# Closing stages of a two-layer perceiver block: place of the weight loads, of the convolution blocks and of a clearing

**Profiler page.** One profiled execution on the slowest core, in us unless ns is written; L12 is line 12 of the kernel. 1 busy time (PEld: TensorE's weight loads), 2 busy tenths in 40 slices (PEclk: granted clock), 3 DMA queues, 4 the chain that ended last, 5 costly groups with the idle time before them and its releaser, 6 DMA issues.

```text
span 1199.2 us, 30458 instructions
## 1 busy us (share of the span) xinstructions
PE 1105.2 (92%) x12991; PEld 734.1 (61%) x12991; DVE 719.8 (60%) x1357; ACT 714.8 (60%) x1387; POOL 209.0 (17%) x126
## 2 busy tenths in 40 slices
PE   7999999999999999617799999999999999999777
PEld 4456666666666666517697456666666666666565
DVE  3776666666666673588323686666666566664343
ACT  4477666677776668352212477667676676767331
POOL 1332122222221110000001331222212212210000
PEclk9999999999999999857999999999999999999899
DMA  9764444434434360530832954444344344350550
GB/s 206 166 147 115 111 124 125 117 97 105 124 105 106 86 198 3 198 120 1 313 100 49 214 127 122 124 124 103 103 114 118 101 109 125 91 157 3 197 181 5
DMA packets 82905, 144.93 MB, mean 121 GB/s; under 512 B 10056, under 2 KB 72400, under 8 KB 82256
## 3 DMA queue, kind: packets, MB, share of 16 engines
q1 hardware_dynamic: 81488, 142.06, 43.2%
q0 software_dynamic: 384, 0.79, 0.5%
q10 hardware_dynamic: 896, 0.12, 0.1%
HBM read 64.64 MB, written 0.15 MB: 54 GB/s over the span
## 4 chain that ended last, share of the span: by engine, by line
PE 66%; DVE 18%; ACT 8%; issue 3%; DMA 3%; SPq 1%; DVEq 0%; ACTq 0%
PE ring L587 35%; PE st L587 17%; PE ot L587 13%; DVE mpart L1325 8%; ACT work L1061 5%; DVE work L1349 1%; DVE work L1345 1%; DMA qst<-rowb 1%; DVE arena L1464 1%; ACT work L1067 1%; DMA arena<-arena 1%; SPq L407 1%; DMA arena<-rows 1%; DMA warena<-ctxT 0%; ACT arena L1096 0%
## 5 line engine op out<-in xcount | busy, mean ns | idle before, releaser
L1325 DVE TENSOR_REDUCE mpart<-ring 128x1 f32<-128x448 f32 x896 | 529.4, 620 | 292.6 <-PE ring L587 288.2
L1061 ACT ACTIVATE work<-st 128x512 f32<-128x512 f32 x784 | 407.3, 601 | 133.7 <-PE st L587 133.0
L587 PE MATMUL ring<-arena,qst 96*128 96x448 bf16 x896 | 284.6, 357 | 5.6 <-DVE mpart L1325 4.2
L587 PE MATMUL st<-qst,arena 97*128 97x128 bf16 x3136 | 240.4, 219 | 3.9 <-DMA qst<-rowb 3.9
L587 PEld LDWEIGHTS st<-qst,arena 97*128 97x128 bf16 x3136 | 205.9, 98 | 45.3 <-ACT work L1061 6.3
L587 PE MATMUL ot<-work,arena 128*17 128x128 f32 x6272 | 228.1, 275 | 3.6 <-issue 0.8
L587 PEld LDWEIGHTS ot<-work,arena 128*17 128x17 f32 x6272 | 144.9, 97 | 67.1 <-issue 30.4
L541 POOL TENSOR_TENSOR arena<-arena 128x896 f32<-128x896 f32 x52 | 98.2, 1888 | 348.7 <-ACT arena L1033 346.8
L587 PEld LDWEIGHTS ring<-arena,qst 96*128 96x128 bf16 x896 | 79.9, 97 | 114.2 <-issue 77.0
L548 POOL TENSOR_TENSOR arena<-arena 128x896 bf16<-128x896 f32 x52 | 98.3, 1890 | 275.8 <-ACT arena L1037 275.4
L587 PE MATMUL ring<-wkv,warena 128*128 128x256 f32 (+1 forms) x616 | 124.9, 400 | 3.0
(11 more groups left out here) (285 smaller groups left out, 776.5 us busy)
## 6 DMA issues: line engine op xcount, KB each, us to landing
arena<-arena SPq DMA_DIRECT2D x336, 224.0 KB, 3.5
arena<-ffn_W SPq DMA_DIRECT2D x16, 1024.0 KB, 13.1
warena<-ctxT SPq DMA_DIRECT2D x60, 224.0 KB, 4.8
warena<-ctxT SPq DMA_DIRECT2D x26, 448.0 KB, 4.4
arena<-f SPq DMA_DIRECT2D x2, 4096.0 KB, 25.0
arena<-scratch_bc SPq DMA_DIRECT2D x1, 2048.0 KB, 7.0
arena<-rows SPq DMA_DIRECT2D x1, 1792.0 KB, 6.9
wkv<-L_wkv SPq DMA_DIRECT2D x8, 128.0 KB, 6.1
```

The lines of the kernel that those rows point to most:

```text
L587: return nc.tensor.matmul(o, l, r, start=start, stop=stop, **kw)
L1061: nc.scalar.activation(pbuf[:, n % 2, half * 512:(half + 1) * 512], st[:, 2 * (n % 2) + half], ACT.Exp).then_inc(*signal(f"{lay}_exp_done"))
L1325: V.reduce_max(mpart[:, 2 * h + hf:2 * h + hf + 1], ring[:, BANKS[step][0], 0:HALF], AX_X).then_inc(*signal(f"{lay}_b_max"))
```

**Timings so far.**

| what | value |
|---|---|
| median of 3 runs | 1204.85 us (1203.16 to 1205.57) |
| profiled execution, own time | 1200.95 us |
| its span | 1199.2 us |
| mean granted TensorE clock | 0.972 |
| PE, DVE, ACT, POOL busy | 92%, 60%, 60%, 17% |
| last product with the values of the second attention ends | 1115.38 |
| last add of the second attention (L1364) | 1122.81 to 1123.23 |
| load of rows1, 1792 KB, from issue to landing | 6.9 us |
| load of w_W2, 1024 KB | 9.6 us |
| loads of f1 and f2, 4096 KB each, median | 25.0 us |
| GpSimd's memset at L563, 48x448 f32, mean of one | 465 ns |
| VectorE's xn at L1206, end of the norm before the projections | 1125.40 |
| last projection of the MLP read by L1636 | 1171.80 |
| L1655, copy into spread, starts | 1178.54 |

**Computes.**

```python
x = x + L1_xattn(layernorm(x), ctx_768)        # 16 heads, 12544 context rows
# L1_attn, linear attention with a convolution and an MLP
Q = layer_norm(x @ Wq + bq); K = layer_norm(x @ Wk + bk); V = layer_norm(x @ Wv + bv)
pQ = tanh(Q @ Wphi_q + bphi_q) + 1; pK = tanh(K @ Wphi_k + bphi_k) + 1
alpha = softmax(mean(Q) . K) * Lq
KV = (pK * alpha)^T V; den = pQ . sum(pK * alpha) + EPS
attn = pQ KV / den
attn = attn + gamma * (conv(attn, conv_w, groups=16, taps=5) + conv_b)
attn = layer_norm(attn)
x = x + attn + gelu(attn @ W1 + b1) @ W2 + b2
# L1_ffn, sets of tokens: in each group of 16 tokens every one of 64 sets picks one
logits = grouped(x) @ controller + tie
perm = (logits == max over the group)
sel = perm^T grouped(x)
inner = relu(sel @ f1 + bias); inter = inner @ f2
x = x + perm inter
```

**Change tried.** SyncE issues the four loads when the semaphore of the products with the values reaches its last count, not when the attention's result is added. VectorE writes `cw` directly after the norm "G". GpSimd clears `wide` after `Gy_full`, and VectorE waits for that ahead of the copy into `spread`.

```diff
--- before.py
+++ after.py
@@ -522,7 +522,7 @@
                 load(w1["conv_w"], a["w1_conv_w"].rearrange("(k p) c o -> p k c o", p=P), "w1_in")
 
             attention_loads("L1", weights1)
-            sp.wait_ge(*done_of("L1_attended"))
+            sp.wait_ge(sem("L1_pv_done"), NCH * UNITS + 2)
             load(rows1, a["rows1"].partition_broadcast(P), "rows1_in")
             load(mlp_w2, chunked(a["w1_W2"]), "W2_in")
             load(f1, a["f1"].rearrange("(k p) n -> p k n", p=P), "f1_in")
@@ -579,6 +579,8 @@
 
             pool.wait_ge(*done_of("ffn_done"))
             attention("L1")
+            pool.wait_ge(*done_of("Gy_full"))
+            nc.gpsimd.memset(wide, 0.0).then_inc(sem("wide_clear"), 1)
 
 
         @block.tensor
@@ -1542,6 +1544,13 @@
                 V.memset(l_["aT"][:, :, 2 + TOK:], 0.0)
                 link(V.memset(l_["ones"], 1.0))
                 norm("G", xr[:, :], xn[:, :])
+                dve.wait_ge(sem("w1_in"), 16 * 8)
+                for k in range(KC):
+                    for t in range(CONV):
+
+                        ins = V.tensor_tensor(l_["cw"][:, k * CONV + t].rearrange("p (g o) -> p g o", o=HD),
+                                              w1["conv_w"][:, k, t:t + 1].broadcast_to([P, P // HD, HD]),
+                                              blockmask.rearrange("p (g o) -> p g o", o=HD), ALU.mult)
                 dve.wait_ge(sem("Gqkv_full"), 3)
                 dve.wait_ge(sem("rows1_in"), 16)
                 for n, b in enumerate(("bq", "bk", "bv")):
@@ -1606,12 +1615,6 @@
                 link(V.reduce_sum(l_["den"], v3(l_["prod"]), AX_X))
                 link(V.tensor_scalar(l_["den"], l_["den"], 1e-6, None, ALU.add))
                 link(V.reciprocal(l_["den"], l_["den"]))
-                for k in range(KC):
-                    for t in range(CONV):
-
-                        ins = V.tensor_tensor(l_["cw"][:, k * CONV + t].rearrange("p (g o) -> p g o", o=HD),
-                                              w1["conv_w"][:, k, t:t + 1].broadcast_to([P, P // HD, HD]),
-                                              blockmask.rearrange("p (g o) -> p g o", o=HD), ALU.mult)
                 dve.wait_ge(*done_of("Gnum_full"))
                 V.tensor_tensor(v3(l_["attn"]), v3(pb[6][:, 0:D]),
                                 l_["den"].rearrange("p (h o) -> p h o", o=1).broadcast_to([P, H, HD]),
@@ -1637,7 +1640,6 @@
 
             def sets():
                 norm("S", xr[:, :], xn[:, :])
-                link(V.memset(wide, 0.0))
                 dve.wait_ge(*done_of("Slog_full"))
                 lg = tmp[0][0:ES, 0:TOK]
                 g3 = lambda t: t.rearrange("p (g t) -> p g t", t=GR)
@@ -1652,6 +1654,7 @@
                                 groupmask.rearrange("p (o g) -> p o g", o=1).broadcast_to([P, ES, NG]),
                                 ALU.mult).then_inc(*signal("Spd_ready"))
                 dve.wait_ge(*done_of("Spd_ready"))
+                dve.wait_ge(sem("wide_clear"), 1)
                 V.tensor_copy(spread[:, :, 0:2 * NG], pdiag.rearrange("p (q r) g -> p q (r g)", r=2)
                               ).then_inc(*signal("Spw_ready"))
                 V.memset(st[:, 2:4], 0.0).then_inc(*signal("Szeros_set"))
```

**Estimate beforehand.** From the second cross-attention's end the kernel was taken as one serial chain of VectorE, ScalarE and TensorE. Gains 0.9 + 1.5 + 0.6 = 3.0 us (0.25%) gave 1201.9 us, range 1200.2 to 1204.0.

**Effect.** The edit hardly moved the run time (-0.36%).

| what | before | after |
|---|---|---|
| median, 17 runs each | 1203.57 us | 1198.75 us |
| lowest to highest | 1199.32 to 1207.03 | 1196.71 to 1205.13 |
| ratio after to before | | 0.9964, 95% interval 0.9950 to 0.9978 |
| profiled execution, its span | 1200.95, 1199.2 us | 1198.95, 1197.1 us |
| mean granted clock of its span | 0.972 | 0.971 |

The change makes the kernel 0.36% faster: 4.3 us, interval 2.6 to 6.0.

What follows compares the result with a forecast made beforehand.

Steps and rivals of the forecast that it cites:

- Loads: Bias add L1548: with rows1 loaded earlier, the projections decide and it starts near 1129.4, not 1130.30; gain 0.9 us.
- Convolution blocks: Stretch before L1616: ten products, 2.11 us, leave it; transposes then wait for clock-keeping matmuls; gain 1.5 us.
- Clearing: Add on the logits, L1644: without the 1.76 us memset it waits for the logits, starting 1175.7, not 1176.26; gain 0.6 us.
- The way to slower: Closing attention steps: loads writing on-chip memory beneath stretch the 8 us chain by half, 4 us, giving 1206 us; slower 0.04.
- the base of the subtraction: Whole kernel: the time before, 1204.85 us, from which the gain of 3.0 us was taken to give 1201.9 us.
- a term put at nothing: Closing stages: the sum held only loads, blocks and clearing, with no entry for TensorE's clock as gain or scatter.

**Why the time came out below the range, with the gain near its forecast.**

The main cause of the gain is work taken out of VectorE's serial chain in the closing stages. In stretches where the granted clock of TensorE was full both before and after, moving the ten products that build the convolution blocks is worth 1.71 us and the clearing 0.57 us; the earlier loads are worth 0.8 us at the add that had waited for them. That is 3.1 us beside a timed 4.3, whose interval (2.6 to 6.0) holds both. With only the blocks moved the kernel took 0.13% less, with only the clearing moved 0.11% less, with only the loads moved 0.07% less; none of these three is clear of no change by the timing alone, but their sum, 0.31%, goes with the 0.36% and, in a second series, 0.39% of the whole. With blocks and clearing moved and the loads left late, it was 0.24% less (0.03% to 0.46%).

Point by point:

- Loads, forecast 0.9 us at the bias add, because the projections to queries, keys and values would decide once the load of `rows1` was there. Measured: 0.77 us in the first trace, 0.83 with the loads alone, 1.59 in the second trace of the change (the add came 14.90 us after the copy of the attention's last products with the values, against 14.13, 14.07 and 13.31). The mechanism was right: the releaser changed from the load to the projections. The load itself took 7.4 us to land beside the others, not the 6.9 that were assumed, which cost nothing, as it was there over 6 us ahead of the add. The size depends on TensorE's clock, since once the load is out of the way the closing projection of the attention and the transposes before it are on that path: 2.07 and 0.70 us in the first trace, 1.72 and 0.45 in the second.
- Convolution blocks, forecast 1.5 of their 2.11 us, because the transposes behind them would then wait for the clock-keeping matmuls. Measured 1.71. That these matmuls hold the transposes was right; the transposes began 0.17 us before the end of their record. In their new place the ten products took the same 2.11 us and delayed nothing.
- Clearing, forecast 0.6 of its 1.76 us, because the logits would then be the wait. Measured 0.57, with GpSimd at 1.80 us against an estimate of 2.1.
- The way to slower, loads that stretch the end of the attention: it did not happen. From the copy to the attention's last add it is 7.41 us with the loads beneath it (busy share of the DMA engines 0.87), and 7.41 without (0.00). The forecast's own ground for this was weaker than it said: when the norm at 1123.7 began, no bytes were moving yet (0.00 from 1123.6 to 1124.2), so only its later steps ran beneath the loads.
- The first step that failed is the base of the subtraction. 3.0 us were taken from 1204.85, the median of three runs, and the range of 3.8 us was set around that. The same kernel had a median of 1203.57 over 17 runs, those three among them, and of 1201.65 and 1202.3 over 35 and 21 in two later series, on two chips. Of the 3.15 us by which 1198.75 lies under 1201.9, 1.28 us are the base. That is not all of it: the range moved down by 1.28 us would begin at 1198.9, and 1198.75 still lies below. The other 1.9 us are a difference of the medians of 4.82 us in the place of 2.95.
- The second step that failed is a term put at nothing: the sum had no entry for TensorE's clock in the closing stages, neither as a gain nor as a scatter of the range. In the first pair of traces it gave 1.10 us at the phi projections and took 1.63 at the MLP, so 3.05 + 1.10 - 1.63 = 2.52, where the tail (from that copy to the last add of the kernel) is 2.54 us shorter, 81.06 us before and 78.52 after. In a second trace of the change the first of these stretches ran at the full clock, and its tail is 4.57 us shorter than before. Whether this term makes up the 1.9 us is not shown.
- Much of the scatter lies outside the closing stages. In the eight traces the copy of the last products with the values, up to which no edit reaches, began between 1115.40 and 1121.89 us, and the tail behind it took 76.29 to 82.29. Over 35 runs of the kernel before, longer runs go with a lower mean granted clock: 0.976 in the shortest (1198.24 us), 0.966 in the longest (1205.94).

The Trainium skill, page "TensorE: Matmul & The Clock Gate", Part 1 on the clock gate, says that the array's default is half its clock, that activity releases it, and that the point of this transition varies from run to run. The traces agree that it varies: in two executions of one and the same program the 7 us around the phi projections had a granted clock of 0.76 and of 1.00, and from the mean product ahead of them to their end it took 5.01 and 3.80 us.

Open: whether the change also lowers the average loss to the clock, which would explain the 1.2 us between 3.1 and 4.3. Filling or shortening TensorE's gap, its idle time ahead of the phi projections (3.32 us before, 2.35 after), went with a slow MLP in all four traces that had it (the change twice, loads alone, gap filled), and the gap left as it was (before, blocks alone, clearing alone, blocks and clearing) with a fast MLP in all four. So the slow MLP, 1.63 us in each case, may be a price of the early loads that the sum above doesn't hold; why a gap over 20 us ahead should decide it, no run shows. And the phi projections were slow in only three of the four with the gap left, and one or two traces of each kernel don't give an average. The mean granted clock of the timed runs doesn't settle it either: 0.973 over 10 runs of the change, 0.970 over 12 with the loads left late, 0.972 over 21 of the kernel before, whose single runs lie between 0.963 and 0.977. The early loads' own worth within the change is open for the same reason: 1198.05 against 1199.35 us, with intervals that overlap.

**What to carry to other kernels.**

Price a move in a serial chain at the distance to the next wait in line, not at the length of what is moved: 2.11 us of products, 1.76 us of clearing and a load that ended an idle time of 4.90 us gave 1.71, 0.57 and 0.8 us. Where the gain is a few us on a kernel whose runs spread over 8, forecast the ratio and take the base from many runs. And before filling or shortening a gap to keep TensorE's clock, look at the stretches behind it: here 12 more clock-keeping matmuls bought 2.3 us up to the end of the projections to phi, 3.2 us were lost at the convolution and the MLP behind them, and in that trace the whole of the closing stages became 0.87 us longer.

**What the runs showed of the hardware that was not expected.**

The same matmuls took 2.0 to 2.1 or 3.2 to 3.4 us (phi projections), 2.51 or 4.1 (convolution), 3.85 or 5.48 (MLP), and the longer times stand where the granted clock was low. The loads are no rival for this: at the phi projections the DMA engines were busy in fast and slow traces alike (a share of 1.04 at 1.99 us, 0.98 at 3.18), and at the MLP in neither (0.01). With the gap ahead of the phi projections filled, the clock was low some 14 us later (the projections began at 1141.49, the convolution at 1155.26), at matmuls that had run at the full clock behind the unfilled gap. And a gap of 3.17 us was followed by a granted clock of 1.00 in one trace, while in three others gaps of 3.03 to 3.32 us were followed by one of 0.57 to 0.62 over 8 to 9 us. A gap of 2.35 us was followed by 0.76 in one execution and by 1.00 in another.

Under GpSimd's memset, 1170.32 to 1172.12, VectorE's instructions were no longer than before: 0.42 us for the last add of the MLP, 0.43 for the norm's statistics and 0.41 for its last step, in both.

```profile
1170.76 0.43 DVE L1203 BATCH_NORM_STATS2 stats<-xr 128x6 f32<-128x256 f32 x1
1171.22 0.18 DVE L1204 BATCH_NORM_AGGREGATE mv<-stats 128x2 f32<-128x6 f32 x1
```

The Trainium skill, page "GPSIMD Engine Reference", section 1 (Specifications), says that GpSimd shares its interfaces to SBUF with VectorE, with contention where a VectorE instruction has two SBUF inputs or runs in a two-port mode. The instructions beneath this memset read one tensor from SBUF each (the add's other input, `ring`, is TensorE's output and lies in PSUM), and the trace agrees as far as it goes; no run here has a VectorE instruction with two tensors from SBUF beneath the memset.
